# New work tables, bank assignments and start lists for a two-attention tower

**Profiler page.** One profiled execution on the slowest core, in us unless ns is written; L12 is line 12 of the kernel. 1 busy time (PEld: TensorE's weight loads), 2 busy tenths in 40 slices (PEclk: granted clock), 3 DMA queues, 4 the chain that ended last, 5 costly groups with the idle time before them and its releaser, 6 DMA issues.

```text
span 1651.2 us, 42681 instructions
## 1 busy us (share of the span) xinstructions
PE 1422.7 (86%) x12695; PEld 658.4 (40%) x12695; DVE 1284.8 (78%) x2494; ACT 1106.1 (67%) x1749; POOL 855.8 (52%) x1726
## 2 busy tenths in 40 slices
PE   3387877877878786379999999999999999999997
PEld 2154555545555454222333333333333333333332
DVE  5577777777777774378898988898899889888982
ACT  2355555555555564118887888788788878887886
POOL 5367666666666663533454545455444545454422
PEclk9689889999999997569999999999999999999999
DMA  6446555554555541122223322222232223222211
GB/s 174 125 140 201 169 172 164 174 167 153 172 163 163 189 149 63 39 90 84 88 63 94 103 65 85 83 86 80 83 96 86 61 93 99 67 87 84 75 50 39
DMA packets 176823, 182.35 MB, mean 110 GB/s; under 512 B 25281, under 2 KB 168553, under 8 KB 176753
## 3 DMA queue, kind: packets, MB, share of 16 engines
q1 hardware_dynamic: 173680, 173.07, 33.8%
q0 software_dynamic: 3072, 8.39, 1.8%
HBM read 96.20 MB, written 83.89 MB: 109 GB/s over the span
## 4 chain that ended last, share of the span: by engine, by line
PE 46%; POOL 4%; issue 3%; DVE 2%; ACT 1%; DMA 1%; SPq 1%; POOLq 0%; DVEq 0%; ACTq 0%
PE ctxp L778 13%; PE sc L713 9%; PE mx L723 5%; PE bankT L713 3%; PE bankA L853 3%; PE bankB L853 3%; PE bankB L836 2%; PE bankA L865 2%; PE bankA L836 2%; PE bankB L796 2%; DVE mf L962 1%; PE bankA L821 1%; POOL wh_v L1133 1%; DMA qstack<-q_stack 1%; POOL uc_q L1091 1%
## 5 line engine op out<-in xcount | busy, mean ns | idle before, releaser
L962 DVE TENSOR_REDUCE mf<-mx 128x1 f32<-128x512 f32 x1024 | 662.0, 683 | 85.2 <-PE mx L723 72.9
L896 ACT ACTIVATE prob<-sc,unfit_f 128x512 f32<-128x512 f32 x688 | 453.6, 695 | 116.0 <-PE sc L713 113.7
L723 PE MATMUL mx<-kstack,qstack 56*128 56x512 f16 x1024 | 356.8, 392 | 9.3 <-DVE mf L962 4.9
L778 PE MATMUL ctxp<-prob,vp 128*32 128x512 f32 x2048 | 269.2, 604 | 0.0
L896 ACT ACTIVATE prob<-bankT,unfit_f 128x512 f32<-128x512 f32 x336 | 231.9, 690 | 27.6 <-PE bankT L713 26.2
L713 PE MATMUL sc<-qstack,kstack 58*128 58x512 f16 x688 | 245.1, 385 | 1.3 <-ACT prob L896 1.2
L896 ACT ACTIVATE prob<-sc,unfit_a 128x512 f32<-128x512 f32 x256 | 166.2, 691 | 84.4 <-PE sc L715 84.0
L964 DVE TENSOR_REDUCE mf<-mx 128x4 f32<-128x512 f32 x256 | 168.6, 680 | 55.9 <-PE mx L725 53.6
L1113 POOL TENSOR_SCALAR msmall<-mf 128x16 f32<-128x16 f32 x128 | 32.6, 255 | 328.0 <-DVE mf L962 305.6
L715 PE MATMUL sc<-qstack,kstack 58*128 58x128 f16 x1024 | 100.4, 231 | 82.4 <-issue 61.8
L1075 POOL COPY vp<-vs 128x64 f32<-128x64 f32 x512 | 94.7, 236 | 95.6 <-DVE vs L997 94.2
(11 more groups left out here) (298 smaller groups left out, 2550.7 us busy)
## 6 DMA issues: line engine op xcount, KB each, us to landing
kstack<-k_stack SPq DMA_DIRECT2D x256, 96.0 KB, 2.3
qstack<-q_stack SPq DMA_DIRECT2D x256, 96.0 KB, 2.3
q_stack<-part_q SPq DMA_DIRECT2D x64, 256.0 KB, 2.2
k_stack<-part_k SPq DMA_DIRECT2D x64, 256.0 KB, 2.4
res<-h_rows SPq DMA_DIRECT2D x32, 512.0 KB, 4.0
pe_t<-in_c_pe SPq DMA_DIRECT2D x16, 512.0 KB, 5.3
h_rows<-emb_t SPq DMA_DIRECT2D x16, 512.0 KB, 4.5
q_stack<-part_q SPq DMA_DIRECT2D x64, 128.0 KB, 2.1
```

The source lines that it names most:

```text
L723: return mm(to[:], qstack[rows, g, jj, t * P:(t + 1) * P], kstack[rows, g, jj, :], start=True, stop=True)
L778: last = mm(ctxp[32 * j:32 * j + 32, :], vp[:, step, h, :], prob[:, at + j, :], start=(step == 0), stop=(step == ph.steps - 1))
L896: nc.scalar.activation(prob[:, at, :], scores[ph.score_bank[g * NB + k]][:], ACT.Exp, scale=unfit[fam][:, 0:1]).then_inc(s["exp_done"], 1)
L962: ins = nc.vector.tensor_reduce(to[:, j, t:t + 1], maxima[ph.max_bank[g * NB + k]][:], AX.X, ALU.max, negate=True)
```

**Starting point.**

- median of 3 runs: 1652.5 us (1648.42 to 1653.64)
- the profiled execution: 1652.99 us
- its span, first to last instruction: 1651.2 us
- PE / DVE / ACT / POOL busy: 86% / 78% / 67% / 52%
- share of the span over which the chain of work that ended last runs on PE: 46%
- moved by DMA: 182.35 MB, mean 110 GB/s

**Computes.**

```python
h = tok(x, emb)                                   # take(emb, tokens) + pe
h = h + attn(layernorm(h), ...)                   # q, v: m / norm(V + B A) * (V + B A); k, out: plain
h = h + ffn(layernorm(h), ...)

# attn, per head: softmax(q k^T * scale) v; then out @ out_w.T + out_b
# ffn:
pooled = hidden_states.mean(axis=1)
logits = relu(pooled @ gw1.T + gb1) @ gw2.T + gb2
top_vals, top_idx = top_k(logits, 2); gates = softmax(top_vals)
# q, k, v, out each: x @ Wm.T + sum over the 2 experts of gate * ((x V^T) * S) U^T + b
```

**Modification.** No instruction handler is touched. The orders of work of all five engines are new in both attentions, and so are the start lists and some banks. In the first attention `wo`, `wq`, `wk`, `wv` of BANKS have no use, so the one bank that matters there is that of `ct0` (B to A); in the second it is that of `wq` (B to A). On SP's list of the first attention `ps` and `prep`, which stood ahead of `md/0/2`, now stand behind it; `st` goes from block 10 to 14. On POOL's list the gather `pg` goes from behind `mh/1/0` to behind `cs/0/1` and `vc/1/0`. In the second attention START may now name pieces behind blocks of item 0 (`20:vc/0/0` and so on). Left out of the diff below are the lists of DVE and ACT for the second attention, and the old start list of the first.

```diff
--- before.py
+++ after.py
@@ -60,51 +60,51 @@
     return j % 2 * 2 + j // 2
 
 
-BANKS = {False: dict(x="A", m="T", q0="B", k0="A", ct1="B", o0="B", o1="T", wo="T", q1="T", k1="B", ct0="B", v0="A", v1="A", t0="T", t1="B", wq="T", wk="A", wv="A", pl="T"),
-         True: dict(x="B", m="B", q0="A", k0="B", ct1="A", o0="A", o1="B", wo="A", q1="A", k1="B", ct0="B", v0="A", v1="B", t0="A", t1="A", wq="B", wk="A", wv="A", pl="A")}
+BANKS = {False: dict(x="A", m="T", q0="B", k0="A", ct1="B", o0="B", o1="T", wo="A", q1="T", k1="B", ct0="A", v0="A", v1="A", t0="A", t1="B", wq="A", wk="T", wv="B", pl="T"),
+         True: dict(x="B", m="B", q0="A", k0="B", ct1="A", o0="A", o1="B", wo="A", q1="A", k1="B", ct0="B", v0="A", v1="B", t0="A", t1="A", wq="A", wk="A", wv="A", pl="A")}
 FIRST = dict(
-    PE="""0:pv/-1/3.0,m/0/1 2:x/-1/3 3:q1_/1/0,q1/1/0,v0_/1/0 4:v0/1/0,ct1/-1/0 5:m/0/2,o0_/-1/0,o0/-1/0,o1_/-1/0,o1/-1/0
-    6:pv/0/0.0,k1_/1/0 7:x/0/0,k1/1/0 8:v1_/1/0,v1/1/0 9:pv/0/1.0,m/0/3 11:x/0/1,pv/0/2.0,t0/2/0,t1/2/0
-    13:m/1/0,x/0/2,q0_/2/0 14:q0/2/0,k0_/2/0 15:pl/-1/0,k0/2/0,ct0/0/0""",
-    DVE="""0:m/0/1 2:x/-1/3 3:q1/1/0 4:pns/2/0,m/0/2,v0/1/0 5:o0/-1/0,o1/-1/0,lns/-1/0 7:x/0/0,lna/-1/0,pna/2/0,k1/1/0
-    9:v1/1/0,m/0/3 11:x/0/1 12:m/1/0 13:x/0/2,q0/2/0 15:k0/2/0,pl/-1/0""",
-    ACT="""0:pv/-1/3.0 3:q1/1/0,ct1/-1/0 5:pv/0/0.0 7:k1/1/0 8:hs/-1/0,xs/2/0 9:pv/0/1.0 11:pv/0/2.0,t0/2/0,t1/2/0 13:q0/2/0
-    15:k0/2/0,ct0/0/0""",
-    POOL="""0:cs/-1/3 2:mh/0/2,vc/0/3,nm/0/0,mh/0/3 4:rb/0/0 6:hs/-1/0 8:xs/2/0,mh/1/0 9:pg/3/0 10:cs/0/0 11:cs/0/1
-    12:vc/1/0,cs/0/2 14:mh/1/1,vc/1/1,vc/1/2,pa/3/0""",
-    SP="""0:sr/0/3 1:md/0/1,sw/1/0 2:sr/1/0 5:rs/0/0 6:ps/2/0 7:prep/3/0 9:md/0/2 10:st/-1/0,sr/1/1 11:sw/1/1,md/0/3
-    13:sr/1/2,s2/-1/0 14:md/1/0""",
+    PE="""0:pv/-1/3.0,m/0/1 1:x/-1/3 2:q1_/1/0,q1/1/0 4:v0_/1/0,ct1/-1/0,v0/1/0 5:m/0/2,o0_/-1/0,o0/-1/0,o1_/-1/0,o1/-1/0
+    6:pv/0/0.0,k1_/1/0 7:x/0/0 8:k1/1/0 9:m/0/3,pv/0/1.0,v1_/1/0 10:v1/1/0 11:x/0/1,pv/0/2.0,t0/2/0,m/1/0 12:t1/2/0
+    13:x/0/2,q0_/2/0,k0_/2/0,k0/2/0 14:q0/2/0 15:pl/-1/0,ct0/0/0""",
+    DVE="""0:m/0/1 1:x/-1/3 2:pns/2/0 3:q1/1/0 4:m/0/2,v0/1/0,o0/-1/0 5:o1/-1/0,lns/-1/0 7:x/0/0,lna/-1/0 8:pna/2/0,k1/1/0
+    9:m/0/3,v1/1/0 11:x/0/1,m/1/0 13:x/0/2,k0/2/0 14:pl/-1/0 15:q0/2/0""",
+    ACT="""0:pv/-1/3.0 2:q1/1/0 3:ct1/-1/0 6:pv/0/0.0 7:k1/1/0 8:hs/-1/0 9:xs/2/0,pv/0/1.0 11:pv/0/2.0,t0/2/0,t1/2/0
+    13:k0/2/0,q0/2/0 15:ct0/0/0""",
+    POOL="""0:cs/-1/3 3:mh/0/2,vc/0/3,nm/0/0 4:mh/0/3,rb/0/0 5:hs/-1/0 8:xs/2/0,mh/1/0,cs/0/0 10:cs/0/1,vc/1/0 12:pg/3/0,vc/1/1
+    13:vc/1/2 14:mh/1/1 15:pa/3/0,cs/0/2""",
+    SP="""2:sr/0/3 3:md/0/1 6:sw/1/0,sr/1/0 7:rs/0/0 9:md/0/2,sr/1/1,prep/3/0 10:sw/1/1,md/0/3 11:s2/-1/0 12:ps/2/0,sr/1/2
+    14:md/1/0,st/-1/0""",
 )
 SECOND = dict(
-    PE="""1:pv/-1/3.3 3:m/0/1,q0_/1/0 5:q0/1/0 7:x/-1/3 9:pv/0/0.0 11:pv/0/0.1 12:k0_/1/0 14:k0/1/0 15:ct1/-1/0 17:pv/0/0.2
-    18:pv/0/0.3 20:o0_/-1/0,m/0/2 22:o0/-1/0 23:o1_/-1/0 24:pv/0/1.0 26:o1/-1/0,wv_/1/0 28:pv/0/1.1 29:wv/1/0,k1_/1/0
-    31:k1/1/0 32:q1_/1/0,q1/1/0 34:pv/0/1.2 36:x/0/0 37:pv/0/1.3 39:m/0/3 40:pv/0/2.0 42:wq_/2/0,wq/2/0,v0_/1/0 44:x/0/1
-    45:v0/1/0 47:pv/0/2.1,pv/0/2.2 49:pv/0/2.3 51:wo_/0/0 52:wo/0/0,v1_/1/0 53:v1/1/0,t0/2/0 54:pv/0/3.0 56:m/1/0,t1/2/0
-    57:x/0/2 59:pv/0/3.1 61:wk_/2/0,wk/2/0,ct0/0/0 63:pv/0/3.2""",
...
-    POOL="""4:cs/-1/3 7:uv/1/0 13:mh/0/2 15:uk/2/0 21:mh/0/3 29:vc/0/3 35:uo/0/0 36:uq/2/0 38:wsv/1/0 39:wsq/2/0,cs/0/0 40:mh/1/0
-    41:vc/1/0 44:vc/1/1,vc/1/2 48:cs/0/1 50:wso/0/0 52:mh/1/1 57:rb/0/0,cs/0/2 59:wsk/2/0""",
-    SP="""2:sr/0/3 4:md/0/1 5:prep/2/0 13:sw/1/0,sr/1/0 19:md/0/2 27:rs/0/0 35:st/-1/0 38:md/0/3,sw/1/1 43:sr/1/1 47:md/1/0
-    48:sr/1/2""",
+    PE="""1:pv/-1/3.3 3:q0_/1/0,m/0/1 5:x/-1/3 7:q0/1/0 9:pv/0/0.0 11:pv/0/0.1 12:k0_/1/0 14:k0/1/0 15:ct1/-1/0 17:pv/0/0.2
+    19:pv/0/0.3 21:o0_/-1/0,m/0/2,o0/-1/0 23:pv/0/1.0 24:o1_/-1/0 26:o1/-1/0,wv_/1/0 28:wv/1/0,k1_/1/0 29:k1/1/0
+    31:pv/0/1.1 33:q1_/1/0 34:pv/0/1.2 36:x/0/0,q1/1/0 38:pv/0/1.3 39:m/0/3 40:pv/0/2.0 42:wq_/2/0,wq/2/0,x/0/1
+    44:v0_/1/0,v0/1/0 45:pv/0/2.1 47:pv/0/2.2 49:pv/0/2.3 51:m/1/0,wo_/0/0,wo/0/0 52:v1_/1/0 54:v1/1/0,t0/2/0
+    56:pv/0/3.0,t1/2/0 58:x/0/2 59:pv/0/3.1 61:wk_/2/0,wk/2/0,ct0/0/0 63:pv/0/3.2""",
...
+    POOL="""10:uv/1/0 16:cs/-1/3 24:uo/0/0 47:vc/0/3 56:uq/2/0 57:mh/0/2,wsv/1/0,mh/0/3 58:uk/2/0 59:wsq/2/0,mh/1/0
+    60:rb/0/0,cs/0/0,wso/0/0 61:vc/1/0,cs/0/1,vc/1/1,cs/0/2 63:mh/1/1,wsk/2/0,vc/1/2""",
+    SP="""9:sr/0/3 14:prep/2/0 21:md/0/1 27:sw/1/0 30:sr/1/0 32:md/0/2 35:sr/1/1 37:rs/0/0,md/0/3 44:sw/1/1 46:md/1/0 48:st/-1/0
+    61:sr/1/2""",
 )
 START = {
...
-    True: """-1:prep/0/0,gm/0/0,g/0/0,t0/0/0,t1/0/0,uq/0/0,uk/0/0,uv/0/0,wq_/0/0,wq/0/0,wk_/0/0,wk/0/0,wsq/0/0
-    -1:wsk/0/0,q0_/0/0,q0/0/0,k0_/0/0,k0/0/0,sw/0/0,q1_/0/0,q1/0/0,k1_/0/0,k1/0/0,sw/0/1,sr/0/0,sr/0/1
-    -1:prep/1/0,wv_/0/0,wv/0/0,wsv/0/0,v0_/0/0,v0/0/0,v1_/0/0,v1/0/0,vc/0/0,vc/0/1,vc/0/2,sr/0/2,uq/1/0
-    -1:uk/1/0,gz/0/0,M/0/0.0,M/0/0.1,M/0/0.2,M/0/0.3,M/0/0.4,M/0/0.5,M/0/0.6,M/0/0.7,M/0/0.8,M/0/0.9
-    -1:M/0/0.10,M/0/0.11,M/0/0.12,M/0/0.13,M/0/0.14,M/0/0.15,mh/0/0,M/0/1.0,M/0/1.1,M/0/1.2,M/0/1.3,t0/1/0
-    -1:M/0/1.4,M/0/1.5,M/0/1.6,M/0/1.7,t1/1/0,m/0/0,md/0/0,M/0/1.8,M/0/1.9,M/0/1.10,M/0/1.11,wq_/1/0,wq/1/0
-    -1:M/0/1.12,M/0/1.13,M/0/1.14,M/0/1.15,mh/0/1,wk_/1/0,wk/1/0,wsq/1/0,wsk/1/0""",
+    -1:sb/0/0,sm/0/0,prep/1/0,sn/0/0,pg/1/0,t0/0/0,t1/0/0,sq/0/0,q0_/0/0,q0/0/0,sq/0/1,k0_/0/0,sw/0/0
+    -1:sw/0/1,k0/0/0,q1_/0/0,q1/0/0,k1_/0/0,sr/0/0,k1/0/0,sr/0/1,sq/0/2,v0_/0/0,ps/1/0,v0/0/0,v1_/0/0
+    -1:v1/0/0,pa/1/0,vc/0/0,vc/0/1,vc/0/2,sr/0/2,sf/0/0,sz/0/0,prep/2/0,pns/1/0,nm/-1/0,pna/1/0,M/0/0.0
+    -1:M/0/0.1,M/0/0.2,M/0/0.3,xs/1/0,M/0/1.0,M/0/1.1,M/0/1.2,pg/2/0,t0/1/0,sw/1/0,M/0/1.3,t1/1/0,q0_/1/0
+    -1:q0/1/0,k0_/1/0,m/0/0,md/0/0,mh/0/0,mh/0/1,pa/2/0,k0/1/0,sg/0/0,sh/0/0""",
+    True: """-1:gm/0/0,prep/0/0,g/0/0,uq/0/0,prep/1/0,t0/0/0,t1/0/0,wq_/0/0,wq/0/0,wk_/0/0,wk/0/0,q0_/0/0,sw/0/0
+    -1:uk/0/0,wsq/0/0,q0/0/0,wsk/0/0,sw/0/1,sr/0/0,k0_/0/0,k0/0/0,q1_/0/0,q1/0/0,k1_/0/0,sr/0/1,sr/0/2
+    -1:k1/0/0,wv_/0/0,wv/0/0,md/0/0,v0_/0/0,v0/0/0,v1_/0/0,v1/0/0,uv/0/0,uq/1/0,wsv/0/0,uk/1/0,gz/0/0
+    -1:t0/1/0,M/0/0.0,M/0/0.1,M/0/0.2,M/0/0.3,M/0/0.4,t1/1/0,M/0/0.5,M/0/0.6,M/0/0.7,M/0/0.8,M/0/0.9
+    -1:M/0/0.10,M/0/0.11,M/0/0.12,M/0/0.13,M/0/0.14,M/0/0.15,wq_/1/0,M/0/1.0,M/0/1.1,M/0/1.2,M/0/1.3
+    -1:M/0/1.4,M/0/1.5,M/0/1.6,M/0/1.7,M/0/1.8,M/0/1.9,m/0/0,M/0/1.10,M/0/1.11,wq/1/0,M/0/1.12,M/0/1.13
+    -1:M/0/1.14,M/0/1.15,wk_/1/0 1:wk/1/0 20:vc/0/0 21:vc/0/1,vc/0/2 47:mh/0/0 55:wsq/1/0 56:mh/0/1 57:wsk/1/0""",
 }
```

More of the change, by code:

```diff
@@ L80 @@
-    18:pv/0/0.3 20:o0_/-1/0,m/0/2 22:o0/-1/0 23:o1_/-1/0 24:pv/0/1.0 26:o1/-1/0,wv_/1/0 28:pv/0/1.1 29:wv/1/0,k1_/1/0
-    31:k1/1/0 32:q1_/1/0,q1/1/0 34:pv/0/1.2 36:x/0/0 37:pv/0/1.3 39:m/0/3 40:pv/0/2.0 42:wq_/2/0,wq/2/0,v0_/1/0 44:x/0/1
-    45:v0/1/0 47:pv/0/2.1,pv/0/2.2 49:pv/0/2.3 51:wo_/0/0 52:wo/0/0,v1_/1/0 53:v1/1/0,t0/2/0 54:pv/0/3.0 56:m/1/0,t1/2/0
-    57:x/0/2 59:pv/0/3.1 61:wk_/2/0,wk/2/0,ct0/0/0 63:pv/0/3.2""",
-    DVE="""3:m/0/1 9:x/-1/3 12:q0/1/0 18:k0/1/0 20:m/0/2 22:o0/-1/0 26:o1/-1/0 29:wv/1/0 32:k1/1/0 36:x/0/0 39:m/0/3 40:q1/1/0
@@ new lines @@
+    44:v0_/1/0,v0/1/0 45:pv/0/2.1 47:pv/0/2.2 49:pv/0/2.3 51:m/1/0,wo_/0/0,wo/0/0 52:v1_/1/0 54:v1/1/0,t0/2/0
+    56:pv/0/3.0,t1/2/0 58:x/0/2 59:pv/0/3.1 61:wk_/2/0,wk/2/0,ct0/0/0 63:pv/0/3.2""",
+    DVE="""3:m/0/1 9:x/-1/3 12:q0/1/0 19:k0/1/0 21:o0/-1/0 22:m/0/2 26:o1/-1/0 29:wv/1/0 33:k1/1/0 36:x/0/0 38:q1/1/0 40:m/0/3
+    42:wq/2/0 44:x/0/1 45:v0/1/0 50:m/1/0 52:wo/0/0 56:v1/1/0 59:x/0/2 61:wk/2/0""",
+    ACT="""2:pv/-1/3.3 11:q0/1/0,pv/0/0.0 14:k0/1/0 15:pv/0/0.1 16:pv/0/0.2 17:ct1/-1/0 18:pv/0/0.3 19:pv/0/1.0,pv/0/1.1
@@ new lines @@
+    21:pv/0/1.2 31:k1/1/0 36:q1/1/0 37:pv/0/1.3 41:pv/0/2.0 45:pv/0/2.1 47:pv/0/2.2 49:pv/0/2.3 52:pv/0/3.0 54:t0/2/0
+    56:t1/2/0 60:pv/0/3.1 61:pv/0/3.2 63:ct0/0/0""",
+    POOL="""10:uv/1/0 16:cs/-1/3 24:uo/0/0 47:vc/0/3 56:uq/2/0 57:mh/0/2,wsv/1/0,mh/0/3 58:uk/2/0 59:wsq/2/0,mh/1/0
+    60:rb/0/0,cs/0/0,wso/0/0 61:vc/1/0,cs/0/1,vc/1/1,cs/0/2 63:mh/1/1,wsk/2/0,vc/1/2""",
+    SP="""9:sr/0/3 14:prep/2/0 21:md/0/1 27:sw/1/0 30:sr/1/0 32:md/0/2 35:sr/1/1 37:rs/0/0,md/0/3 44:sw/1/1 46:md/1/0 48:st/-1/0
@@ L95 @@
     False: """-1:prep/0/0,sl/0/0,sk/0/0,pg/0/0,sk/0/1,sa/0/0,pa/0/0,ps/0/0,pns/0/0,nm/-2/0,sd/0/0,pna/0/0,xs/0/0
[L96 to L99, removed]
@@ L100 @@
-    -1:q0_/1/0,q0/1/0,k0_/1/0,k0/1/0,sw/1/0,prep/2/0,pg/2/0,pa/2/0,sg/0/0,sh/0/0""",
-    True: """-1:prep/0/0,gm/0/0,g/0/0,t0/0/0,t1/0/0,uq/0/0,uk/0/0,uv/0/0,wq_/0/0,wq/0/0,wk_/0/0,wk/0/0,wsq/0/0
-    -1:wsk/0/0,q0_/0/0,q0/0/0,k0_/0/0,k0/0/0,sw/0/0,q1_/0/0,q1/0/0,k1_/0/0,k1/0/0,sw/0/1,sr/0/0,sr/0/1
-    -1:prep/1/0,wv_/0/0,wv/0/0,wsv/0/0,v0_/0/0,v0/0/0,v1_/0/0,v1/0/0,vc/0/0,vc/0/1,vc/0/2,sr/0/2,uq/1/0
-    -1:uk/1/0,gz/0/0,M/0/0.0,M/0/0.1,M/0/0.2,M/0/0.3,M/0/0.4,M/0/0.5,M/0/0.6,M/0/0.7,M/0/0.8,M/0/0.9
```

**Estimate beforehand.** First attention bound by waits between engines, second with PE nearly full: about 25 us from 14 steady items plus 5 us from start lists and second attention, 1652.5 - 30, gives about 1623 us, between 1596 and 1652.

**Effect.** The edit hardly moved the run time (+0.44%).

Over 20 runs each the kernel took 1659.33 us (1649.05 to 1666.81) against 1652.1 us before; the ratio is 1.0044, 95% interval 1.0029 to 1.006. It is slower, by 7 us. The profiled execution took 1660.82 us, its span is 1659.0 us.

The account below looks back on a forecast made before the run.

Parts of the forecast that it names:

- a gain of 25: First attention: 1.8 us kept an item, over 14 steady items about 25 us.
- The transfer of the maxima leaves 2.3 us earlier: SP, first attention: put ahead of stores and loads, it leaves at about 422.2 instead of 424.47, some 2.3 us earlier.
- The gather behind two context splits takes most of a 1.3 us wait of PE: POOL, first attention: moving the gather should take most of the 1.3 us PE waits for these splits.
- Half of up to 3.6 us an item comes back as waits: First attention: together up to 3.6 us an item; part returns as waits for exponentials, DVE or POOL; 1.8 us kept.
- the way to end slower: Gather waits for later store, POOL delays maxima and context split; items lose 1 us net, about 1668 us; slower 0.11.
- waits for DVE: First attention: among the waits, with those for exponentials or POOL, as which part of the 3.6 us would come back.
- Start lists and second attention, 5 us: New start lists and second attention: 5 us, an estimate; DVE idle there 21.5 of 200 us, PE only 2.2.

**Why the prediction was wrong.**

The prediction was 1623 us (1596 to 1652), faster; the kernel took 1659.33 us. The 7 us are a net: some 35 us lost in the first attention, where a gain of 25 was forecast, and 28 us won in the second and the handover to it, where 5 us were counted, start lists included.

**Main cause.** In the new list of SyncE for the first attention the store of the embedded rows stands six blocks later, behind the store of another result, and goes out 16.3 us behind the residual load instead of 0.7. The gather of the next rows overwrites what is stored, so POOL, which runs its list in order, waits 2.0 us an item for the store, and everything behind it on POOL comes later. For one piece of that, the split of the next item's maxima, PE waited 16.7 us over 7 items, against 2.7 us over 8 before. With this one entry moved back by three blocks, and nothing else, that wait was 7.3 us over 8 items, the kernel took 1627.71 us instead of 1659.33, and an item of the first attention 37.8 us instead of 41.0.

**Second cause.** DVE's normalisation of the embedded rows stands one maximum later in its list. There it meets a float16 split on POOL. One item of the kernel after, DVE and then POOL:

```profile
404.54 3.51 DVE L1051 TENSOR_SCALAR hnew<-hout,aggr,root 128x256 f32<-128x256 f32 x4 [0.44 <-POOL root L1150]
407.96 0.68 DVE L964 TENSOR_REDUCE mf<-mx 128x4 f32<-128x512 f32 x1
408.56 3.18 DVE L1051 TENSOR_SCALAR xn<-emb_t,aggr,root 128x256 f32<-128x256 f32 x4
```

```profile
405.38 2.50 POOL L1081 TENSOR_TENSOR res<-res,bias_ao 128x1024 f32<-128x1024 f32 x1
409.37 2.22 POOL L1139 TENSOR_TENSOR hnewh<-hnew,hnewh 128x1024 f16<-128x1024 f32 x1 [1.48 <-ACT hnewh L929]
413.07 2.14 POOL L1139 TENSOR_TENSOR xh<-xn,xh 128x1024 f16<-128x1024 f32 x1 [1.48 <-ACT xh L929]
```

Three of the four pieces of `xn` take about 0.40 us and one takes up to 2.21 us, the length of the 2.22 us POOL instruction beside it; in the kernel before, the longest of 32 took 0.41 us and the four together 1.4 us. PE then waits 2.8 us for the maxima behind it, and POOL 1.5 us for `xh`. With the early store and the normalisation one place earlier the kernel took 1609.76 us instead of 1627.71. What the late normalisation costs while the store is late too was not measured. The Trainium skill, "SBUF — State Buffer", section "SBUF: two separate sides", says that GpSimd and VectorE, the latter in a two-port mode among others, take a shared pair of ports under an exclusive lock: the instruction that takes it first holds it for its whole length, and the other is blocked. The trace agrees: the group of `xn` ends at 411.74 us, 0.15 us behind the POOL instruction that ends at 411.59. In which mode VectorE ran, the trace doesn't show.

**Step by step.**

- *The transfer of the maxima leaves 2.3 us earlier.* Right: it left 0.55 us behind the residual load instead of 3.03. Moved alone in the kernel before, it brought 1.8 us an item and took the kernel from 1650.61 to 1630.83 us. That this equals the 1.8 us that the prediction kept is partly chance, since those were to be half of what transfer and gather win together.
- *The gather behind two context splits takes most of a 1.3 us wait of PE.* No gain is shown. The wait does go in the kernel after, but it stood off the path: with the early store it is back (10.4 us over 8 items, as before), with the gather in its old place as well it is 4.4 us, and the item is 37.8 us both times.
- *Half of up to 3.6 us an item comes back as waits, those of POOL behind the later store among them, and 1.8 us are kept.* This is the step that failed: the item lost 3.5 us. The chain was named, as the way to end slower, at a net loss of 1 us an item, with a small chance; the late store alone cost 3.2 us. (Its price of 1668 us is 16 items at 1 us. By the forecast's own 14 items and 5 us won elsewhere it would be 1661.5 us; that this lies near 1659.33 is luck, for both halves were far off.) The kernel has the gather wait for the store, the list has the store six blocks later, and a block there is 2.3 us: POOL's queue behind the gather should have been followed, block by block, to what PE needs of it.
- *DVE's list.* The prediction named waits for DVE but did not read its list for what runs beside it on POOL. The move of one place cost about 1.5 us an item (37.8 to about 36.3).
- *Sum for the item.* 37.5 - 1.8 + 3.2 + 1.5 is 40.4 us; measured 41.0. The remaining 0.6 us is open. Among the other moves is the bank of the first token transpose, T to A, which is in the diff though the text above it calls the bank of `ct0` the only one that matters; it was not tried.
- *Start lists and second attention, 5 us.* Much too low: with only the second attention's tables new the kernel took 1624.64 us against 1652.56, and the first attention's new start list brought the first mark 6 us forward. PE was shown busy for 197.85 of 200 us, and I took that as full. The shown share hid slack: an item went from 56.9 to 55.3 us with the same instructions, while what ACT waited for scores fell from 118.8 to 93.0 us over 14 items. POOL's list alone gave 0.4 us of the 1.6 (1647.44 us against 1650.61); what makes up the rest isn't shown.

**The clock is a follower.** PE's granted clock fell to 1.2 GHz behind each of three gaps an item instead of one, and per item PE is shown 3.9 us busier, while the item lost 3.5 us. Spare products in two gaps brought the clock from 0.84 back to 0.92, the kernel of before having 0.91, and the time only to 1653.65 us, 5.7 us less; the steady item stood at 39.6 us, against 37.5 before.

**What to carry to other kernels.**

Where engines run fixed lists, follow each moved entry to every entry behind it that waits for it, on the other lists too: one store moved by three blocks on a DMA queue was worth 3.2 us an item, more than the 1.8 us of the transfer put ahead of it, since the gather that waited for it blocked a whole in-order queue. Keep a VectorE normalisation from SBUF to SBUF clear of long GpSimd instructions, and look for instructions of one group whose longest is a multiple of the shortest. And when two halves of a program change, time a mark that recurs once an item: here a net of 7 us was 35 us lost and 28 us won.

**What was not expected of the hardware.**

- A VectorE `tensor_scalar` of 128x256 float32 from SBUF to SBUF takes 0.40 us, and 2.21 us when a 2.22 us GpSimd `tensor_tensor` runs beside it. The output normalisation shows the same in every kernel here: between 200 and 500 us the longest takes 2.43 to 2.46 us beside a 2.5 us GpSimd add.
- In the kernel after, PE's gaps of 2.0 to 2.8 us, 9 to 16 us apart, were each followed by 3.4 to 6.9 us at the lower clock (worked out from 0.72 over 6 us and 0.57 over 8 us).
- PE shown 98.9% busy (197.85 of 200 us) in the second attention still had room for about 3% more: an item went from 56.9 to 55.3 us.
